# x3 is transposed ahead of the two projections of x2, and the first feed-forward product follows q and k

## The chip, the cores and the metric

One core of a Trainium2 chip runs the whole program. The metric is the device time of one execution in microseconds: 538.34 us is the median of three runs of the kernel before (538.12 to 538.63).

## The reference, cut to what matters

A batch of 128 x 128 item ids goes through three layers. The first gathers an embedding, a geographic and a visit feature for each id, projects each, applies gelu, fuses them, normalises over 64 features and adds a tenth of that to the embedding:

```
h = item_emb + 0.1 * layer_norm(gelu(cat @ w_fuse + b_fuse)) * (id != 0)
```

The second is attention with 4 heads of 16 over the 128 tokens of each row, on a normalised input (x2 below); the third is a feed-forward layer with 256 hidden units on another normalised input (x3 below), of which in each row only the 63 tokens of highest router weight are kept and scaled by that weight:

```
h = h + attention(layernorm(h))          # x2 = layernorm(h): q, k, v
h = h + keep63(w) * (gelu(layernorm(h) @ w1 + b1) @ w2 + b2)   # x3 = layernorm(h)
```

## The kernel before, in words

The 128 rows are worked on in 32 groups of four (`GB = 4`, `NG = 32`). One step `i` of a software pipeline does five stages for five different groups: `a = i + 2` (gather, first layer), `b = i + 1` (x2, q, k, v), `c = i` (scores, softmax), `e = i - 1` (attention output), `d = i - 2` (x3, feed-forward). Steps run from -2 to 33. Steps -2 to 3 and the last ones are written out; steps 4 to 29 are a hardware loop of 13 turns with two steps each (on VectorE and GpSimd the loop ends at step 27). From step 30 on there is no stage `a`, and steps 32 and 33 have neither `b` nor `c`.

Each engine carries out its own list of a step in the order in which it is written; an instruction whose semaphore is not up holds everything behind it on that engine. Nothing reorders the lists. What matters here, by engine and line:

- TensorE, stretch under study: x2's transposes (L900, bank 4), the transposes back of the attention values (L817), the transpose of the row maxima (L908, waits for VectorE's `max_ready`), q (L915), k (L920), x3's two transposes (L927, wait for `x3_ready`), the attention output's transposes (L760, wait for `o_ready`), the transposes of the first layer's `fused` (L941), the first feed-forward product (L951, eight matmuls, waits for ScalarE's copy `x3t_out`), v (L958), and the transposed scores (L826). Later in the step: the second feed-forward product (L784), the output projection (L774), the next gather's transposes (L842), scores (L863), and the first layer's products (L871 to L892), the first of which waits for VectorE's addition into `R` (L624).
- ScalarE: the copies and activations that follow these: `fused` (L430), `x2t` (L435), `max_t` (L439), `q_s` (L445), `x3t` (L451), `hid` (L457, a table load and two activations), `prob` (L464, a table load and four activations). In steps 32 and 33 it also scales parts of `Y` (L403), written between `q_s` and `x3t`.
- VectorE: the row maxima of heads 0 to 3 (L612; the last two follow each other), then x3 = c3 * rs3 (L529), the sums' reciprocals and `o` (L662, L665), `k_s` (L672), the statistics `st1` of the transposed `fused` (L507, wait for `ft_ready` of L941), `o_t` (L680, waits for L760), and from there the rest of the first layer up to `R` (L709), `st2`, `W` (L716), `Y` (L603), and at the head of the next step the addition of the attention output (L624) and both normalisations again.
- GpSimd raises the variances to -1/2 (L313), issues the gathers, and does the router product `xw` (L371). SyncE moves the transposed maxima `max_t` into a row of `q_s` by a DMA (L274).

In the last steps VectorE also picks the 63 best tokens (L557 to L576) behind `o_t` and `W`, and GpSimd and VectorE add the routed output and store it.

Of the kernel before, what the change touches and what calls it, by code (L numbers as in the profile page):

```python
# [33 lines left out]
ACT = mybir.ActivationFunctionType  # L34
AX = mybir.AxisListType.X

P = 128
D = 64
# [41 lines left out]
def build(nc, ids, table, packed, out):  # L80
    with ExitStack() as ctx:
# [8 lines left out]
        w = {n: wt[:, a:b] for n, (a, b) in COL.items()}  # L90
        wo_part = sb("wo_part", [P, 3, D], BF16)
        wo_rest = sb("wo_rest", [P, 2, D])
        ident = w["ident"]
# [47 lines left out]
        x3 = sb("x3", [P, GB, D])  # L141
        x3t = sb("x3t", [P, 2 * P])
# [14 lines left out]
        bank = [psum[:, n, :] for n in range(8)]  # L157
# [31 lines left out]
        def wait(eng, name, per, g, k=None, alone=False):  # L189

            k = per if k is None else k
            if type(g) is int:
                if g < 0:
                    return
                if g >= NG:
                    g, k = NG - 1, per
            eng.wait_ge(S[name], g * per + k)  # L200
            if alone and type(g) is not int:
                eng.sem_inc(passed, 1)

        def ends(eng, name, per, g, k=None, alone=False):

            if type(g) is int:
                wait(eng, name, per, g, k, alone)

        def on(g):

            return type(g) is not int or 0 <= g < NG
# [23 lines left out]
        def ffn_bank(d):  # L237

            return 1 if late(d + 1) else 6
# [155 lines left out]
        @block.scalar  # L395
        def _(act):
            def scale_routed(n):

                act.wait_ge(coef_ready, 1)
                wait(act, "y_ready", 1, TAIL // GB - 1)  # L400
                first, count = DVE_SUMS[n]
                for q in range(first, first + count):
                    last = act.activation(Y[:, q, :], Y[:, q, :], ACT.Copy, scale=coef[:, q:q + 1])  # L403
                last.then_inc(act_scaled, 1)

            act.wait_ge(consts_ready, 1)
            act.wait_ge(zeros_ready, 3)

            def step(i, odd, half):
                a, b, c, e, d = i + 2, i + 1, i, i - 1, i - 2  # L410
                if on(a):
                    wait(act, "gt_ready", 1, a)
                    act.activation(ig_in[:, :], bank[4][:, :], ACT.Copy).then_inc(S["gt_out"], 1)
                    wait(act, "vt_ready", 1, a)
                    act.activation(vi_in[0:GB * VD, :], bank[5][0:GB * VD, 0:P], ACT.Copy
                                   ).then_inc(S["vt_out"], 1)
                    wait(act, "ig_ready", 1, a)
                    act.activation(cat[:, :], bank[6][:, :], ACT.Gelu, bias=w["b_ig"]  # L418
                                   ).then_inc(S["cat_ready"], 1)
                    wait(act, "vi_ready", 1, a)  # L420
                    act.activation(catv[:, :], bank[7][:, 0:2 * P], ACT.Gelu, bias=w["b_vi"]
                                   ).then_inc(S["catv_ready"], 1)
                if on(e):
                    wait(act, "pv_ready", 1, e)
                    act.activation(pv_t[:, :], bank[5][:, :], ACT.Copy
                                   ).then_inc(S["pvt_out"], 1)
                if on(a):
                    wait(act, "fu_ready", 1, a)
                    ends(act, "ft_ready", 1, a - 1)
                    act.activation(fused[:, :], bank[6][:, 0:2 * P], ACT.Gelu, bias=w["b_fu"]  # L430
                                   ).then_inc(S["fused_ready"], 1)
                if on(b):
                    wait(act, "xt_ready", 1, b)
                    ends(act, "v_ready", 1, b - 1)
                    act.activation(x2t[:, :], bank[4][:, 0:2 * P], ACT.Copy).then_inc(S["x2t_ready"], 1)  # L435
                if on(c):
                    wait(act, "mt_ready", 1, c)
                    ends(act, "max_row_in", 16, c - 1)
                    act.activation(max_t[:, :], bank[0][0:GB * HEADS, 0:P], ACT.Copy  # L439
                                   ).then_inc(S["max_t_ready"], 1)  # L440
                if on(b):

                    wait(act, "q_ready", 2, b)
                    ends(act, "st_ready", HEADS, b - 2)
                    act.activation(by_row(q_s[1 - odd][:, :]), two_banks(Q_BANKS),  # L445
                                   ACT.Identity, bias=w["b_q"]).then_inc(S["qs_ready"], 1)
                if late(i):
                    scale_routed(ACT_SCALES[i - NG])
                if on(d):
                    wait(act, "x3t_ready", 1, d)  # L450
                    act.activation(x3t[:, :], bank[ffn_bank(d) + 1][:, 0:2 * P], ACT.Copy  # L451
                                   ).then_inc(S["x3t_out"], 1)
                if on(d):
                    ends(act, "f2_ready", 1, d - 1)
                    for m in range(2):
                        wait(act, "f1_ready", 4, d)
                        act.activation(by_row(hid[:, m, :]), two_banks((ffn_bank(d), ffn_bank(d) + 1), m),  # L457
                                       ACT.Gelu_apprx_tanh, bias=w["b_1"][:, m:m + 1]
                                       ).then_inc(S["hid_ready"], 1)
                for h in range(HEADS):  # L460
                    if on(c):
                        ends(act, "pv_ready", 1, c - 1)
                        wait(act, "st_ready", HEADS, c, h + 1)
                        act.activation(prob[:, :, h, :],  # L464
                                       bank[h].rearrange("p (b q) -> p b q", b=GB),
                                       ACT.Exp, scale=SCALE).then_inc(S["prob_ready"], 1)

            pipeline(act, step)


# [279 lines left out]
        def _(pe):  # L750
            pe.wait_ge(consts_ready, 1)
            pe.wait_ge(zeros_ready, 3)
            mm = nc.tensor.matmul
# [59 lines left out]
            def values_back(e):  # L813

                wait(pe, "pvt_out", 1, e)
                for s in range(GB):
                    last = mm(bank[5][:, s * P:(s + 1) * P], pv_t[:, s * P:(s + 1) * P], ident,  # L817
                              start=True, stop=True, is_transpose=True)
                last.then_inc(S["pb_ready"], 1)
# [11 lines left out]
            def step(i, odd, half):  # L831
                a, b, c, e, d = i + 2, i + 1, i, i - 1, i - 2
# [4 lines left out]
                if on(a):  # L837
# [3 lines left out]
                    for s in range(GB):  # L841
                        last = mm(bank[4][:, s * P:(s + 1) * P], G[odd][:, s, 0:2 * D], ident,  # L842
                                  start=True, stop=True, is_transpose=True)
                    last.then_inc(S["gt_ready"], 1)
                if on(a):
# [4 lines left out]
                       start=True, stop=True, is_transpose=True).then_inc(S["vt_ready"], 1)  # L850
                if on(c):
# [7 lines left out]
                    for at in range(GB):  # L859
                        tok = slice(at * P, (at + 1) * P)  # L860
                        for h in range(HEADS):
                            rows = slice(ROW * h, ROW * h + ROW)
# [40 lines left out]
                    last.then_inc(S["xt_ready"], 1)  # L903
                if on(e):
                    values_back(e)
                if on(c):
                    wait(pe, "max_ready", GB, c)
                    mm(bank[0][:, 0:P], neg_max[:, :], ident, start=True, stop=True,  # L908
                       is_transpose=True).then_inc(S["mt_ready"], 1)
# [11 lines left out]
                           start=True, stop=True, tile_position=(r * D, 0)  # L921
                           ).then_inc(S["k_ready"], 1)
                if on(d):
                    wait(pe, "x3_ready", 1, d)
                    ends(pe, "catv_ready", 1, d + 4)
                    for j in range(2):
                        last = mm(bank[ffn_bank(d) + 1][:, j * P:(j + 1) * P],  # L927
                                  x3[:, 2 * j:2 * j + 2, :].rearrange("p r d -> p (r d)"),
                                  ident, start=True, stop=True, is_transpose=True)
                    last.then_inc(S["x3t_ready"], 1)  # L930
                if on(e):
                    attention_t(e)
                if on(e) and late(i):
# [3 lines left out]
                if on(a):  # L937
# [3 lines left out]
                        last = mm(bank[5][:, n * P:(n + 1) * P], fused[:, n * P:(n + 1) * P],  # L941
                                  ident, start=True, stop=True, is_transpose=True)
                    last.then_inc(S["ft_ready"], 1)
                if on(d):

                    wait(pe, "x3t_out", 1, d)
                    ends(pe, "fused_ready", 1, d + 4)
                    for m in range(2):
                        for r in range(2):
                            rows = slice(r * D, r * D + D)  # L950
                            mm(bank[ffn_bank(d) + r][:, m * 2 * P:(m + 1) * 2 * P],  # L951
                               w["w_1"][rows, m * P:(m + 1) * P], x3t[rows, :],
                               start=True, stop=True, tile_position=(r * D, 0)
                               ).then_inc(S["f1_ready"], 1)
                if on(b):
                    wait(pe, "qs_ready", 1, b)
                    for j in range(2):
# [79 lines left out]
```

## Time and profile before

| | |
|---|---|
| median of 3 runs | 538.34 us |
| the profiled execution | 543.24 us, span 541.3 us |
| granted TensorE clock, mean | 0.945 of full speed |
| TensorE busy | 471.5 us, 87% of the span |
| VectorE busy | 436.1 us, 81% |
| ScalarE busy | 373.7 us, 69% |
| GpSimd busy | 344.2 us, 64% |

Busy time is time in which an instruction of the engine is under way. Matmuls are pipelined, and their ends are modelled, so that two groups that follow each other overlap in the rows; the distance from one start to the next is the better measure of what a group costs. A bracket at the end of a row gives the idle time of the engine just before it and what ended that time.

### The profile page before, as it was taken

How to read it: one execution, taken by the hardware profiler on the slowest of the kernel's cores; microseconds unless marked ns; L12 is line 12 of the kernel's file. 1: busy time of each engine (PE TensorE's matmuls, PEld its weight loads, DVE VectorE, ACT ScalarE, POOL GpSimd, SP SyncE). 2: the span in 40 equal slices, each digit the busy share in tenths (PEclk: the TensorE clock that was granted, in tenths of full speed). 3: DMA queues.
4: the chain of work that ended last, by engine and by line, in shares of the span. 5: the costliest groups of instructions: out<-in, count | busy, mean ns of one | idle time of the engine just before them, and what ended most of it. 6: DMA issues, size and time to landing. Idle time of an engine off the chain costs nothing.

```text
span 541.3 us, 16134 instructions
## 1 busy us (share of the span) xinstructions
PE 471.5 (87%) x5636; PEld 365.3 (67%) x5636; DVE 436.1 (81%) x1657; ACT 373.7 (69%) x630; POOL 344.2 (64%) x410
## 2 busy tenths in 40 slices
PE   0677799999999999999999999999998999977753
PEld 0455676777777777777777777777776777755642
DVE  1256768888898888888888888888987889868787
ACT  0325657877888888787777777778887787734630
POOL 5466556667767667777777666776776767321564
PEclk9999989999999999999999999999999999978555
DMA  3111111111111111111111111111111111000344
GB/s 106 23 25 24 25 27 25 22 17 20 21 19 24 24 24 24 24 24 24 24 24 24 23 20 21 18 20 21 18 24 24 24 24 24 1 2 4 79 116 116
DMA packets 23716, 15.80 MB, mean 29 GB/s; under 512 B 18832, under 2 KB 21520, under 8 KB 23568
## 3 DMA queue, kind: packets, MB, share of 16 engines
q0 software_dynamic: 6144, 9.97, 13.0%
q1 hardware_dynamic: 17552, 5.58, 3.8%
q8 instruction: 11, 0.18, 0.1%
q14 instruction: 9, 0.07, 0.0%
HBM read 11.08 MB, written 4.19 MB: 28 GB/s over the span
## 4 chain that ended last, share of the span: by engine, by line
DVE 39%; PE 23%; issue 19%; POOL 9%; ACT 4%; DVEq 3%; DMA 2%; POOLq 0%; ACTq 0%; SPq 0%
DVE st L507 7%; DVE neg_max L612 7%; POOL rs L313 5%; DVE mv L514 5%; PE psum L915 4%; DVE s L529 4%; PE psum L920 3%; DVE rm L704 2%; ACT prob L464 2%; PE psum L927 2%; DVE R L709 2%; POOL G L305 2%; PE psum L863 2%; DVE x L529 2%; PE psum L871 2%
## 5 line engine op out<-in xcount | busy, mean ns | idle before, releaser
L313 POOL TENSOR_TENSOR rs<-ve,minus_half 128x4 f32<-128x4 f32 x96 | 101.0, 1052 | 107.8 <-DVE ve L517 107.3
L305 POOL DMA_INDIRECT G<-table,idx x128 | 125.2, 978 | 40.3 <-issue 36.6
L612 DVE TENSOR_REDUCE neg_max<-psum 128x4 f32<-128x512 f32 x128 | 84.1, 680 | 3.8 <-PE psum L863 3.8
L784 PE MATMUL psum<-wt,hid 128*128 128x64 f32 x512 | 68.8, 291 | 1.6 <-ACT hid L457 1.6
L784 PEld LDWEIGHTS psum<-wt,hid 128*128 128x128 f32 x512 | 64.5, 205 | 5.5 <-ACT hid L457 2.0
L464 ACT ACTIVATE prob<-psum 128x512 f32<-128x512 f32 x128 | 66.1, 603 | 1.9 <-PE psum L826 1.6
L863 PE MATMUL psum<-k_s,q_s 32*128 32x128 f32 x1024 | 39.4, 292 | 12.4 <-ACT prob L464 12.4
L863 PEld LDWEIGHTS psum<-k_s,q_s 32*128 32x128 f32 x1024 | 33.6, 194 | 19.8 <-issue 14.0
L672 DVE TENSOR_SCALAR k_s<-psum,wt 128x512 f32<-128x512 f32 x32 | 24.0, 751 | 26.9 <-PE psum L920 26.9
L457 ACT ACT_TABLE_LOAD x31 | 39.8, 1283 | 8.5 <-PE psum L951 8.1
L464 ACT ACT_TABLE_LOAD x32 | 41.1, 1283 | 5.7 <-PE psum L826 5.2
L457 ACT ACTIVATE hid<-psum,wt 128x512 f32<-128x512 f32 x64 | 40.5, 683 | 5.4 <-PE psum L951 5.0
L507 DVE BATCH_NORM_STATS2 st<-R 128x6 f32 (+1 forms) x256 | 39.2, 216 | 5.3 <-DVE R L709 3.2
L871 PE MATMUL psum<-ig_in,wt 128*128 128x512 f32 x64 | 38.1, 679 | 6.2 <-DVE R L624 3.3
L951 PE MATMUL psum<-x3t,wt 64*128 64x256 f32 x256 | 40.1, 436 | 1.0 <-ACT x3t L451 0.2
L826 PE MATMUL psum<-q_s,k_s 32*128 32x128 f32 x1024 | 38.2, 285 | 1.6 <-DMA q_s<-max_t 0.9
L418 ACT ACT_TABLE_LOAD x30 | 38.5, 1283 | 0.5
L418 ACT ACTIVATE cat<-psum,wt 128x512 f32<-128x512 f32 x32 | 22.0, 687 | 24.3 <-PE psum L871 24.3
L430 ACT ACTIVATE fused<-psum,wt 128x256 f32<-128x256 f32 x32 | 15.2, 474 | 32.8 <-PE psum L892 32.8
L826 PEld LDWEIGHTS psum<-q_s,k_s 32*128 32x128 f32 x1024 | 31.8, 187 | 6.3 <-DMA q_s<-max_t 1.9
L808 PE MATMUL psum<-prob,V 128*32 128x128 f32 x1024 | 36.0, 283 | 0.0
L514 DVE BATCH_NORM_AGGREGATE mv<-st 128x2 f32<-128x6 f32 x384 | 35.4, 153 | 0.2
(112 smaller groups left out, 1072.7 us busy)
## 6 DMA issues: line engine op xcount, KB each, us to landing
out<-R SPq DMA_DIRECT2D x11, 256.0 KB, 2.9
G<-table,idx POOLq DMA_INDIRECT x128
wt<-packed SPq DMA_DIRECT2D x1, 1028.0 KB, 5.2
out<-R SPq DMA_DIRECT2D x2, 512.0 KB, 4.1
q_s<-max_t SPq DMA_DIRECT2D x32, 8.0 KB
out<-R SPq DMA_DIRECT2D x2, 128.0 KB, 2.6
ids_sb<-ids SPq DMA_DIRECT2D x1, 64.0 KB, 1.9
```

Of the source, the lines that this page charges most:

```text
L305: pool.indirect_dma_start(G[par][:, b, :], None, table, bass.IndirectOffsetOnAxis(ap=idx[par][:, b:b + 1], axis=0),).then_inc(gathered[par ...
L313: pool.tensor_tensor(rs[:, :], ve[:, :], minus_half[:, :], ALU.pow).then_inc(S[dst], 1)
L418: act.activation(cat[:, :], bank[6][:, :], ACT.Gelu, bias=w["b_ig"]).then_inc(S["cat_ready"], 1)
L457: act.activation(by_row(hid[:, m, :]), two_banks((ffn_bank(d), ffn_bank(d) + 1), m), ACT.Gelu_apprx_tanh, bias=w["b_1"][:, m:m + 1]).then_ ...
L464: act.activation(prob[:, :, h, :], bank[h].rearrange("p (b q) -> p b q", b=GB), ACT.Exp, scale=SCALE).then_inc(S["prob_ready"], 1)
L507: last = dve.bn_stats(st[:, b, :], src(b))
L514: last = dve.bn_aggr(mv[:, b, :], st[:, b, :])
L612: dve.tensor_reduce(neg_max[:, GB * h:GB * h + GB], bank[h].rearrange("p (b k) -> p b k", b=GB), AX, ALU.max, negate=True).then_inc(S["max ...
L784: last = mm(bank[ffn_bank(d) + 1][:, s * D:(s + 1) * D], hid[:, m, slot(s)[0]], w["w_2"][:, m * D:(m + 1) * D], start=(m == 0), stop=(m == 1))
L826: last = mm(bank[h][:, tok], k_s[odd][rows, tok], q_s[odd][rows, tok], start=True, stop=True, tile_position=(ROW * h, 0))
L863: last = mm(bank[h][:, tok], q_s[odd][rows, tok], k_s[odd][rows, tok], start=True, stop=True, tile_position=(ROW * h, 0))
L871: mm(bank[6][:, :], w["w_ig"], ig_in[:, :], start=True, stop=True).then_inc(S["ig_ready"], 1)
```

## The change

Two groups of TensorE's list are moved up, and one copy of ScalarE's. Nothing is added or removed.

```
 # ScalarE
 max_t copy (waits mt_ready)
+if on(d):
+    wait(act, "x3t_ready", 1, d)
+    act.activation(x3t, bank[ffn_bank(d) + 1][:, 0:2 * P], ACT.Copy) -> x3t_out
 q_s (waits q_ready)
 if late(i): scale_routed(...)
-x3t copy

 # TensorE
 x2's transposes; values_back(e)
+if on(d):
+    wait(pe, "x3_ready", 1, d)
+    ends(pe, "catv_ready", 1, d + 4)
+    x3's two transposes -> x3t_ready
 transpose of neg_max (waits max_ready)
 q, k (wait x2t_ready)
-x3's two transposes
+if on(d):
+    wait(pe, "x3t_out", 1, d)
+    ends(pe, "fused_ready", 1, d + 4)
+    first feed-forward product, 8 matmuls -> f1_ready
 attention_t(e)
 if late: project(e); in step 33 ffn_second(NG - 2)
 if on(a): transposes of fused -> ft_ready
-first feed-forward product
 v (waits qs_ready)
```

## Rows read from the trace of the kernel before

**Rows 1.** The page's chain that ended last: shares of the span by engine.

```profile
DVE 39%; PE 23%; issue 19%; POOL 9%; ACT 4%; DVEq 3%; DMA 2%; POOLq 0%; ACTq 0%; SPq 0%
```

**Rows 2.** The chain in order of time, step 15: start, duration, work.

```profile
261.33 1.21 DVE neg_max L612 x2
...
264.95 0.62 DVE st L507 x4
```

**Rows 3.** Timeline of TensorE, step 15 and the next: start, duration, line, output and input.

```profile
262.59 0.33 PE L908 MATMUL psum<-wt,neg_max 128*128 128x128 f32 x1
262.85 0.70 PE L915 MATMUL psum<-x2t,wt 64*128 64x256 f32 x4
263.38 0.60 PE L920 MATMUL psum<-x2t,wt 64*128 64x256 f32 x4
263.91 0.44 PE L927 MATMUL psum<-wt,x 128*128 128x128 f32 x2
264.19 0.39 PE L760 MATMUL psum<-ident_bf,o 128*128 128x128 bf16 x4
264.41 0.39 PE L941 MATMUL psum<-wt,fused 128*128 128x128 f32 x2
264.82 1.13 PE L951 MATMUL psum<-x3t,wt 64*128 64x256 f32 x8
265.89 0.71 PE L958 MATMUL psum<-wt,x2t 128*128 128x128 f32 x4
...
270.78 1.17 PE L863 MATMUL psum<-k_s,q_s 32*128 32x128 f32 x32 [0.22 <-ACT prob L464]
272.14 1.10 PE L871 MATMUL psum<-ig_in,wt 128*128 128x512 f32 x2 [0.19 <-DVE R L624]
```

**Rows 4.** Timeline of VectorE, step 15.

```profile
261.25 1.28 DVE L612 TENSOR_REDUCE neg_max<-psum 128x4 f32<-128x512 f32 x2
262.45 0.41 DVE L529 TENSOR_TENSOR x<-c,rs 128x256 f32<-128x256 f32 x1
...
264.05 0.75 DVE L672 TENSOR_SCALAR k_s<-psum,wt 128x512 f32<-128x512 f32 x1 [0.57 <-PE psum L920]
```

**Rows 5.** Who waited for whom: us in total, times, longest.

```profile
DVE neg_max L612 <- PE psum L863: 3.8, 5, 1.7
```

**Rows 6.** Timeline of ScalarE, step 15.

```profile
262.95 0.27 ACT L439 ACTIVATE max_t<-psum 16x128 f32<-16x128 f32 x1 [0.32 <-PE psum L908]
263.62 0.69 ACT L445 ACTIVATE q_s<-psum,wt 128x512 f32<-128x512 f32 x1 [0.40 <-PE psum L915]
264.38 0.38 ACT L451 ACTIVATE x3t<-psum 128x256 f32<-128x256 f32 x1
```

**Rows 7.** Timeline of TensorE, line 908 in steps 4 and 28.

```profile
104.31 0.27 PE L908 MATMUL psum<-wt,neg_max 128*128 128x128 f32 x1
...
450.96 0.33 PE L908 MATMUL psum<-wt,neg_max 128*128 128x128 f32 x1
```

**Rows 8.** Timeline of VectorE, reciprocals of steps 3, 4 and 29.

```profile
89.28 0.26 DVE L662 RECIPROCAL rsum<-psum 128x16 f32<-128x16 f32 x1 [0.56 <-PE psum L817]
...
104.51 0.26 DVE L662 RECIPROCAL rsum<-psum 128x16 f32<-128x16 f32 x1 [0.71 <-PE psum L817]
...
465.11 0.26 DVE L662 RECIPROCAL rsum<-psum 128x16 f32<-128x16 f32 x1 [0.39 <-PE psum L817]
```

**Rows 9.** Timelines of TensorE (step 31) and ScalarE (step 32).

```profile
496.69 2.08 PE L951 MATMUL psum<-x3t,wt 64*128 64x256 f32 x8
...
510.22 3.92 ACT L403 ACTIVATE Y<-Y,coef 128x64 f32<-128x64 f32 x16
```

**Rows 10.** Timeline of VectorE, step 25, the scale of the first normalisation.

```profile
413.06 0.52 DVE L704 TENSOR_TENSOR rm<-rs,valid 128x4 f32<-128x4 f32 x1 [1.81 <-POOL rs L313]
```

**Rows 11.** Timeline of TensorE, waits of steps 2 and 26.

```profile
66.18 2.09 PE L863 MATMUL psum<-k_s,q_s 32*128 32x128 f32 x32 [2.31 <-ACT prob L464]
...
417.43 1.10 PE L871 MATMUL psum<-ig_in,wt 128*128 128x512 f32 x2 [1.01 <-DVE R L624]
```

More of the change, by code:

```diff
@@ L440, in step @@
                                    ).then_inc(S["max_t_ready"], 1)
+                if on(d):
+                    wait(act, "x3t_ready", 1, d)
+                    act.activation(x3t[:, :], bank[ffn_bank(d) + 1][:, 0:2 * P], ACT.Copy
+                                   ).then_inc(S["x3t_out"], 1)
                 if on(b):
@@ L448, in step @@
                     scale_routed(ACT_SCALES[i - NG])
[L449 to L452, printed above, removed]
                 if on(d):
@@ L905, in step @@
                     values_back(e)
+                if on(d):
+                    wait(pe, "x3_ready", 1, d)
+                    ends(pe, "catv_ready", 1, d + 4)
+                    for j in range(2):
+                        last = mm(bank[ffn_bank(d) + 1][:, j * P:(j + 1) * P],
+                                  x3[:, 2 * j:2 * j + 2, :].rearrange("p r d -> p (r d)"),
+                                  ident, start=True, stop=True, is_transpose=True)
+                    last.then_inc(S["x3t_ready"], 1)
                 if on(c):
@@ L923, in step @@
                 if on(d):
[L924 to L930, printed above, removed]
+                    wait(pe, "x3t_out", 1, d)
+                    ends(pe, "fused_ready", 1, d + 4)
+                    for m in range(2):
+                        for r in range(2):
+                            rows = slice(r * D, r * D + D)
+                            mm(bank[ffn_bank(d) + r][:, m * 2 * P:(m + 1) * 2 * P],
+                               w["w_1"][rows, m * P:(m + 1) * P], x3t[rows, :],
+                               start=True, stop=True, tile_position=(r * D, 0)
+                               ).then_inc(S["f1_ready"], 1)
                 if on(e):
@@ L943, in step @@
                     last.then_inc(S["ft_ready"], 1)
[L944 to L954, printed above, removed]
                 if on(b):
```

## The prediction, made before the changed kernel was run

> **What bounds the kernel now.** I read the page's chain of waits first, then the same chain in order of time in the steady stretch, then the timelines of TensorE, VectorE and ScalarE over two steps, and last the list of who waited for whom. The page's chain spends more on VectorE than on any other engine [rows 1]. In order of time it shows a ring with one short visit to TensorE: VectorE's last two maxima end at 262.54; TensorE then does the maxima's transpose, q, k, x3's transposes, the attention output's transposes and those of `fused` [rows 3]; VectorE resumes at 264.95 with `st1` and stays the chain's owner, but for one power on GpSimd, until the next maxima [rows 2]. The reader is to see two things. First, the visit, 264.95 - 262.54 = 2.41 us, is the only part of a step in which VectorE has run out of work: it idles 0.57 us ahead of `k_s`, and `k_s` ends at 264.80, just as `fused` comes back [rows 2, 4]. So `k_s` leaves no cover for a later `fused`. Second, the opposite wait hardly exists: VectorE waited for the scores only 3.8 us in all, in 5 places [rows 5], while TensorE waits for VectorE at L871 [rows 3]. TensorE's 87% of busy time is therefore not the bound in the stretch. Steps 4 to 28 begin at a distance of (450.96 - 104.31) / 24 = 14.44 us [rows 7].
>
> **The change, part by part.** All that is moved lies in that visit, or beside it.
>
> *x3's transposes ahead of the maxima's.* VectorE writes x3 behind its last maxima: it ends at 262.45 + 0.41 = 262.86, against 261.25 + 1.28 = 262.53 for the maxima [rows 4]. TensorE takes its list in order, so the maxima's transpose, which started at 262.59, now stands behind a wait for x3, with q, k and everything after them. This wait costs 262.86 - 262.53 = 0.33 us. The two transposes themselves take 264.19 - 263.91 = 0.28 us from start to start [rows 3]; they now stand ahead of L908 instead of behind k, so for `fused` this is no change. For `k_s` it is 0.33 + 0.28 = 0.61 us later.
>
> *The feed-forward product ahead of the transposes of the attention output and of `fused`.* Its eight matmuls take 265.89 - 264.82 = 1.07 us from start to start [rows 3]. Before, they stood behind `fused`; now `fused` stands behind them: 1.07 us on the ring.
>
> *Whether the copy of x3 is in time.* Count from the start T of x3's transposes. L908 starts at T + 0.28, q at + 0.54, k at + 1.07, and the product could start at + 1.60 (the distances 0.26, 0.53 and 0.53 of rows 3). ScalarE starts `max_t` 0.36 us after L908, at + 0.64; the copy follows its 0.27 us at + 0.91 and ends at + 1.29 with its own 0.38 [rows 3, 6]. That is 0.3 us ahead of need, so I take nothing for it; without this cover it would add what it is late by. `q_s` wants q at q's start + 0.77 (263.62 - 262.85), T + 1.31, and so is not held up by the copy either [rows 3, 6]. `max_t` leaves for SyncE's DMA 0.61 us later, and the transposed scores on the same TensorE list start 1.39 us later less the 1.07 us that no longer lie between `fused` and v; VectorE does not wait for what comes of them [rows 5].
>
> So a step of the stretch is longer by 0.33 + 1.07 = 1.40 us. VectorE would idle about 0.57 + 0.61 = 1.2 us ahead of `k_s` and some 0.8 us ahead of `st1`, and nothing behind can give it back, since from `st1` to x3 VectorE's list is dense. What is gained lies off the ring: `hid` and `prob` no longer stand behind `fused`, so TensorE reaches L871 earlier with respect to VectorE and waits there for `R` (0.19 us now [rows 3]) about 1.07 + 0.2 us longer.
>
> *Bounds for one step.* Below: 0.33, if the product were hidden (VectorE's idle 0.57 us [rows 4] taken as slack). Above: 1.40 plus 0.4 us, the copy's whole length on the path. I take 1.40, since each of its two terms is a distance of rows on the ring.
>
> *The sum.* Steps 5 to 28: 24 x 1.40 = 33.6. Steps 2, 3, 4 and 29 have both stages too, but there VectorE waits for TensorE at the reciprocal, by 0.56, 0.71 and 0.39 us in three of them [rows 8], so the ring is not tight: 4 x 1.40 - 1.66 = 3.9 (between 0 and 5.6). The end, steps 30 to 33, has no `fused`. In step 30 the feed-forward path is the longer one and gains some 0.4 us (k to product without the other transposes). In step 31 `o_t`, on which the choice of the 63 tokens follows, is behind L760, and that now behind the product: 2.08 us at the slower clock that TensorE has there [rows 9], and about 1 us for L908, `max_t` and the copy ahead of it (0.28 + 0.27 + 0.38 and hand-overs [rows 3, 6]): 3.1. In step 32 again L760 behind the product, 2.1, and at the same time the scaling of Y (3.92 us [rows 9]) behind the copy, which comes to 0.4 after the 2 us are counted: 2.5. In step 33 the product moves ahead of a wait for coefficients that is long in any case: 0. The end makes -0.4 + 3.1 + 2.5 = 5.2 (0 if VectorE and GpSimd had slack there, 7 if both waits add in full). One thing comes back: in step 25 VectorE waits 1.81 us for GpSimd's power, late in its own list [rows 10]; VectorE arrives there 1.40 us later in the new order, so of this wait 1.4 goes.
>
> 33.6 + 3.9 + 5.2 - 1.4 = 41.3 us. Against the profiled execution's 543.24 us this gives 584.5; that execution stands 4.9 us above the median of the runs, and I add the same 41.3 to the median: 538.34 + 41.3 = 579.6, rounded to 579.5.
>
> **The rivals.**
>
> *A: the product is hidden, the x3 wait alone counts.* 28 x 0.33 = 9 us and nothing at the end: 547. For it speaks VectorE's idle time ahead of `k_s`; against it that `k_s` ends within 0.15 us of `st1`'s start, so that `fused` ends the wait [rows 2, 4].
>
> *B: faster.* The ring that really sets the step goes through ScalarE: product, table load, `hid`, table load, `prob`, scores L863, first layer, `fused`. The product would start 1.60 us after T instead of 264.82 - 262.59 = 2.23 us after L908, 0.63 us earlier: 28 x 0.63 = 17.6 us, 521. It decides if TensorE's first product L871 is held by the scores ahead of it and not by `R`. Against it: L871's wait for VectorE in the steady step [rows 3] and VectorE's 3.8 us [rows 5]. For it: L863's own wait for `prob`, 0.22 us [rows 3], and the first steps, where VectorE idles at the reciprocal [rows 8].
>
> *C: TensorE's clock falls in each step.* TensorE would wait about 1.5 us ahead of L871 and some 0.5 us for x3. After a wait of 2.31 us the scores took 2.09 us in place of 1.17, that is the clock was at 1.2 and not 2.4 GHz; after one of 1.01 us L871 still took the 1.10 us of the steady step [rows 3, 11]. The new wait lies between. At the slower clock the product takes 2.08 us in place of 1.13 [rows 3, 9], 0.84 more; if TensorE's whole visit from T to `fused`, 2.9 us by the distances above, ran so, a step would cost 0.84 x 2.9 = 2.4 us more: 24 x 2.4 = 59, 638. The Trainium skill, "TensorE: Matmul & The Clock Gate", section "A second HAM failure mode: psum-queue depth-cycling", says that frequent short idle stretches between groups of matmuls can make the clock swing between its two levels; by that the 638 would be the time, by the row with 1.01 us it would not.
>
> *D: the copy of x3 is late.* ScalarE's list is in order, and the copy now waits behind `max_t`; if it costs 0.4 us a step, 28 x 0.4 = 11 us more: 591.
>
> **How the numbers follow.** The forecast has 0.78, with its own range 572 to 586 (0.15 us a step either way is 3.6; the early and last steps 2 to 5). A and what lies between it and the forecast 0.08, B 0.04, no change 0.02 (A with all of it hidden), C 0.04, D 0.04. A range of 567 to 588 leaves out B, C, no change, most of A and part of D. 0.2% of 538 us is 1.1 us, about what a measurement of this kernel can tell from no change; by these cases faster has 0.04, the same 0.02, slower 0.94.
>
> **What would show it.** In the changed kernel: x3's transposes start within 0.1 us of the end of x3 on VectorE, with a wait for it; L951 follows k without idle time (with idle time it is D); VectorE waits about 1.2 us ahead of `k_s` and then again 0.8 us ahead of `st1`, for L941; L871 waits over 1 us for `R`; the distance of L908 is 15.8 us where it was 14.4; in step 31 the token choice starts about 3 us later after the last maxima. The prediction is wrong if the distance of L908 in the stretch is below 15.4 or above 16.2, if VectorE's wait for `fused` is not there, or if TensorE's matmuls of the stretch take the times of the slower clock.

## The result and the profile after

The changed kernel takes 571.38 us (median of 10 runs, 568.88 to 574.59) against 538.48 us for the kernel before on the same chips (median of 10): ratio 1.0596, 95% interval 1.0563 to 1.0629. That is 30.3 to 33.9 us slower; 41.3 had been forecast. The time lies inside the stated 567 to 588 us, and 0.6 us below the 572 to 586 that the forecast had as its own. The profiled execution of the changed kernel took 568.98 us, 2.4 us under its median, with a span of 566.9 us.

The page's chain that ended last, shares of the span by engine, changed kernel:

```profile
DVE 41%; issue 23%; PE 16%; POOL 15%; DVEq 3%; DMA 1%; ACT 1%; POOLq 0%; ACTq 0%
```

VectorE leads it as in [rows 1]. The distances of the maxima's transpose (now L916) say how much a step has grown. TensorE's timeline, steps 4 and 28:

```profile
100.54 0.27 PE L916 MATMUL psum<-wt,neg_max 128*128 128x128 f32 x1
...
473.80 0.27 PE L916 MATMUL psum<-wt,neg_max 128*128 128x128 f32 x1
```

(473.80 - 100.54) / 24 = 15.55 us a step, against 14.44 in [rows 7]. Both means hold the long step 25 of [rows 10]; around step 16 two steps in a row take 15.52 us on average, where they took 14.37. TensorE's timeline in step 16 of the changed kernel, the counterpart of [rows 3] (start, duration, line, output and input; in brackets the idle time before and what ended it):

```profile
286.56 0.44 PE L910 MATMUL psum<-wt,x 128*128 128x128 f32 x2 [0.49 <-DVE x L529]
286.84 0.27 PE L916 MATMUL psum<-wt,neg_max 128*128 128x128 f32 x1
287.04 0.70 PE L923 MATMUL psum<-x2t,wt 64*128 64x256 f32 x4
287.58 0.60 PE L928 MATMUL psum<-x2t,wt 64*128 64x256 f32 x4
...
288.01 1.03 PE L938 MATMUL psum<-x3t,wt 64*128 64x256 f32 x8
288.97 0.40 PE L760 MATMUL psum<-ident_bf,o 128*128 128x128 bf16 x4
289.20 0.39 PE L952 MATMUL psum<-wt,fused 128*128 128x128 f32 x2
...
296.93 1.10 PE L871 MATMUL psum<-ig_in,wt 128*128 128x512 f32 x2 [1.00 <-DVE R L624]
```

VectorE in the same step, the counterpart of [rows 2, 4]:

```profile
284.90 1.28 DVE L612 TENSOR_REDUCE neg_max<-psum 128x4 f32<-128x512 f32 x2
286.10 0.41 DVE L529 TENSOR_TENSOR x<-c,rs 128x256 f32<-128x256 f32 x1
...
288.25 0.75 DVE L672 TENSOR_SCALAR k_s<-psum,wt 128x512 f32<-128x512 f32 x1 [1.11 <-PE psum L928]
289.75 0.62 DVE L507 BATCH_NORM_STATS2 st<-psum 128x6 f32<-128x64 f32 x4 [0.75 <-PE psum L952]
```

The reader is to see how the visit to TensorE has grown. x3 ends at 286.51 and its transposes start at 286.56: TensorE has waited for x3, with the maxima (ready at 286.18) behind. Then come q, k and the feed-forward product without a gap, and only then `fused`. VectorE, which idled 0.57 us in this place, idles 1.11 us for k and 0.75 us more for `fused`; the second wait is all but new, since between `k_s` and `st1` there had been 0.15 us (264.80 to 264.95 [rows 2, 4]). From x3's end to `st1` it is 289.75 - 286.51 = 3.24 us; before it was 264.95 - 262.86 = 2.09. The difference, 1.15 us, is what a step has grown by (15.52 - 14.37). TensorE pays with idle time of its own, 1.00 us ahead of L871, where it waits for `R`, and 0.76 us ahead of the transposed scores (L826).

Who waited for whom on VectorE over the whole execution (us in total, times, longest):

```profile
DVE k_s L672 <- PE psum L928: 40.4, 32, 4.2
DVE st L507 <- PE psum L952: 32.3, 29, 11.8
...
DVE neg_max L612 <- PE psum L863: 2.9, 5, 1.1
```

Of the 29 waits for `fused`, 28 are those of steps 2 to 29, 0.63 to 0.75 us each; the longest, 11.8 us, is in the first microseconds of the program, and the kernel before has it too. The wait for the scores is as small as in [rows 5]. The row of the stretch from 105 to 460 us gives its length, then the busy time of TensorE's matmuls, its weight loads, VectorE, ScalarE and GpSimd, then the granted clock (1.00), the DMA's share and GB/s. The clock did not fall:

```profile
105.00:460.00 355.00, 304.37 (x4028) 247.39 (x4025) 289.15 (x1117) 262.91 (x434) 232.40 (x275) 1.00 0.13 20
```

ScalarE's timeline, the counterpart of [rows 6]:

```profile
287.15 0.27 ACT L439 ACTIVATE max_t<-psum 16x128 f32<-16x128 f32 x1 [0.94 <-PE psum L916]
287.32 0.36 ACT L443 ACTIVATE x3t<-psum 128x256 f32<-128x256 f32 x1
287.82 0.69 ACT L449 ACTIVATE q_s<-psum,wt 128x512 f32<-128x512 f32 x1
```

The copy ends at 287.68, 0.33 us ahead of the product.

### The profile page after: what moved, and what is told of

Same layout as the page of the kernel before. It is cut to its first block, busy times and chain, and to the rows that moved or that the text cites. A ratio compares the mean times of both kernels' runs of the same rounds, so it can differ in the third digit from the quotient of the medians.

```text
span 566.9 us, 16134 instructions
## 1 busy us (share of the span) xinstructions
PE 452.3 (80%) x5636; PEld 362.4 (64%) x5636; DVE 435.0 (77%) x1657; ACT 372.9 (66%) x630; POOL 345.0 (61%) x410
## 4 chain that ended last, share of the span: by engine, by line
DVE 41%; issue 23%; PE 16%; POOL 15%; DVEq 3%; DMA 1%; ACT 1%; POOLq 0%; ACTq 0%
DVE st L507 7%; DVE neg_max L612 7%; POOL rs L313 7%; POOL G L305 6%; DVE mv L514 5%; DVE s L529 4%; PE psum L938 4%; DVE x L529 3%; PE psum L923 3%; DVE rm L704 3%; DVE R L709 2%; PE psum L910 2%; PE psum L928 2%; PE psum L760 2%; DVE ve L517 1%
## 5 line engine op out<-in xcount | busy, mean ns | idle before, releaser
L871 PE MATMUL psum<-ig_in,wt 128*128 128x512 f32 x64 | 36.2, 647 | 26.8 <-DVE R L624 24.9
L826 PE MATMUL psum<-q_s,k_s 32*128 32x128 f32 x1024 | 38.1, 284 | 22.9 <-issue 21.3
L826 PEld LDWEIGHTS psum<-q_s,k_s 32*128 32x128 f32 x1024 | 32.6, 187 | 28.3 <-issue 23.0
L507 DVE BATCH_NORM_STATS2 st<-psum 128x6 f32<-128x64 f32 x128 | 19.9, 218 | 32.3 <-PE psum L952 32.3
L938 PE MATMUL psum<-x3t,wt 64*128 64x256 f32 x256 | 36.0, 403 | 1.6 <-ACT x3t L443 1.6
```

The source lines that it names most:

```text
L507: last = dve.bn_stats(st[:, b, :], src(b))
L826: last = mm(bank[h][:, tok], k_s[odd][rows, tok], q_s[odd][rows, tok], start=True, stop=True, tile_position=(ROW * h, 0))
L938: mm(bank[ffn_bank(d) + r][:, m * 2 * P:(m + 1) * 2 * P], w["w_1"][rows, m * P:(m + 1) * P], x3t[rows, :], start=True, stop=True, tile_pos ...
```

## The experiments

Theory: a step is a ring through VectorE with one visit to TensorE, and it grows by what is put into that visit. Rivals were, in turn, that the wait for x3 is the main cost, that the copy's place does not matter, and that another engine's path sets the step. Experiments 1 to 4 take the change apart by its two moves and by its place in the program.

**1. x3's transposes and the copy early, the product at its old place.**

```
 # the changed kernel
-first feed-forward product behind k
 transposes of fused
+first feed-forward product
 v
```

> Only x3's transposes and the copy are moved up; the feed-forward product stays behind the transposes of fused. Ring theory (a step grows by what is put between x3's end and fused): only the wait for x3 is left, 0.27 to 0.33 us a step, step 14.65 to 14.70 us, 545 to 549 us in all. Rival, the wait for x3 in front of the maxima, q and k is the main cost: nearly the whole loss stays, 565 us or more. On the product's own length: if it is short in the changed kernel (0.96 us to the next group, 1.07 before) because its input is there in time, it is 0.96 here too; if it is short because it follows k, it is 1.07 here.

Measured: 547.66 us, ratio 1.0177 (1.0123 to 1.0231). TensorE and, below the dots, VectorE in this kernel:

```profile
291.00 0.60 PE L928 MATMUL psum<-x2t,wt 64*128 64x256 f32 x4
291.54 0.40 PE L760 MATMUL psum<-ident_bf,o 128*128 128x128 bf16 x4
291.77 0.39 PE L941 MATMUL psum<-wt,fused 128*128 128x128 f32 x2
292.09 1.13 PE L951 MATMUL psum<-x3t,wt 64*128 64x256 f32 x8
293.15 0.71 PE L958 MATMUL psum<-wt,x2t 128*128 128x128 f32 x4
...
291.68 0.75 DVE L672 TENSOR_SCALAR k_s<-psum,wt 128x512 f32<-128x512 f32 x1 [1.12 <-PE psum L928]
292.34 0.61 DVE L507 BATCH_NORM_STATS2 st<-psum 128x6 f32<-128x64 f32 x4
```

The wait for `fused` has gone while that for k stays, and the maxima's transposes stand 14.69 us apart, 0.32 more than before in the same stretch (14.37): the x3 wait, as the ring theory has it. So this wait is a quarter of the loss and the product the rest, 15.52 - 14.69 = 0.83 us a step. The product takes 293.15 - 292.09 = 1.06 us here, as before, although its copy was long there; with k directly ahead it took 288.97 - 288.01 = 0.96. An early input alone does not make it short; it has to follow k without a gap as well (experiment 5 has k ahead and a gap).

**2. The product early, x3's transposes at their old place.**

```
 # the kernel before
 x3's two transposes
+first feed-forward product
 transposes of the attention output, of fused
-first feed-forward product
```

> Only the feed-forward product is moved up, right behind x3's transposes at their old place; the copy stays behind q_s. Ring theory: the product (about 1.0) and the wait for the copy (about 0.4, no longer beside other matmuls) both stand ahead of fused: about 1.6 us a step, step 16.0, 578 to 586 us, more than the whole change. Rival, the wait for x3 is the main cost: it is not there, so 540 to 548 us.

Measured: 587.62 us, ratio 1.0899 (1.085 to 1.0948), a step 16.09 us. The product on TensorE, and `st1` on VectorE:

```profile
297.59 1.13 PE L938 MATMUL psum<-x3t,wt 64*128 64x256 f32 x8 [0.47 <-ACT x3t L451]
...
299.43 0.62 DVE L507 BATCH_NORM_STATS2 st<-psum 128x6 f32<-128x64 f32 x4 [1.86 <-PE psum L952]
```

That is 1.6 us above the expected 578 to 586. Half of the change is worse than the whole: the product now stands in the visit together with its wait for the copy. The rival, which gave 540 to 548, falls. Within the change, x3's early transposes and the copy's earlier place buy the copy its time.

**3. and 4. The change in the hardware loop alone, and in the written-out steps alone.**

```
 # 3: steps 4 to 29 in the new order, the others as before
+if on(d) and type(i) is not int:  (new place)
+if on(d) and type(i) is int:      (old place)
 # 4: the two conditions exchanged
```

> The change in steps 4 to 29 (the hardware loop) alone, the written-out steps as before. If the loss is 1.14 us in each loop step as the distances in the two profiles say, 27 to 29 us: 565.5 to 567.5 us. If the written-out steps cost the 7 us of my sum, this is 571.4 - 7 = 564 us.

Measured: 568.67 us, ratio 1.0543 (1.0484 to 1.0602), 29.3 us by the ratio, just above the 27 to 29 that the distances gave; steps 4 to 28 stand 15.56 us apart, as in the whole change.

> The change in the written-out steps (2, 3, 30 to 33) alone, the loop as before. By my sum (about 2 early, 5.2 at the end) 545.5 us. If the end is cheaper, as the two profiles' distances from step 29 on suggest (about 2), 540 to 541.5 us.

Measured: 542.86 us, ratio 1.0063 (1.0036 to 1.009), that is 1.9 to 4.9 us. Loop and rest add up to the whole loss (29.3 + 3.4 = 32.7). The time lies between the two expected, 540 to 541.5 and 545.5: the written-out steps cost half of the 7 us that the sum had for them.

**5. The changed kernel with the copy left behind q_s.**

```
 # ScalarE
-x3t copy
 q_s
+x3t copy
```

> The changed kernel with ScalarE's copy of x3 left behind q_s, as before the change. Ring theory: the product then waits for q_s and the copy, about 0.9 us a step after k, all of it ahead of fused: step 16.4 us, 26 steps, 592 to 596 us. Rival, the copy's place doesn't matter to VectorE: 571 us.

Measured: 599.98 us, ratio 1.1115 (1.1075 to 1.1154), a step 16.46 us, 0.94 more than in the changed kernel. The product on TensorE:

```profile
287.66 1.14 PE L938 MATMUL psum<-x3t,wt 64*128 64x256 f32 x8 [0.66 <-ACT x3t L451]
288.73 0.40 PE L760 MATMUL psum<-ident_bf,o 128*128 128x128 bf16 x4
```

This is what rival D of the prediction describes, at more than twice its price of 0.4 us a step, as here the copy waits for `q_s` too: a late copy goes onto the ring in full. The 0.3 us of cover that the prediction counted was real, and moving the copy was needed. From step 29's maxima to the end this kernel takes 83.0 us, where the changed one took 78.5 and 80.5; the expected 592 to 596, made up of 26 steps, leave that out. The product takes 288.73 - 287.66 = 1.07 us: k is directly ahead of it in the list, but the wait stands between.

**6. The changed kernel with the maxima's transpose ahead of x3's again.**

```
+transpose of neg_max
 x3's two transposes
-transpose of neg_max
 q, k
```

> The changed kernel with the transpose of the maxima ahead of x3's transposes again, so that TensorE does it while VectorE is still writing x3. Ring theory: 0.20 us a step of the wait for x3 is filled with that work, k_s and fused come 0.20 us earlier: step 15.3 us, 26 steps, 566 us. Rival, the 0.33 us is not a wait on the ring but a cost of the transposes themselves: 571 us.

Measured: 568.37 us, ratio 1.0539 (1.0507 to 1.0572), a step 15.42 us.

```profile
286.34 0.33 PE L908 MATMUL psum<-wt,neg_max 128*128 128x128 f32 x1 [0.15 <-DVE neg_max L612]
286.68 0.44 PE L914 MATMUL psum<-wt,x 128*128 128x128 f32 x2
287.05 0.70 PE L923 MATMUL psum<-x2t,wt 64*128 64x256 f32 x4
```

The transpose fits into the wait, but only 0.10 of the 0.20 us comes back (15.52 to 15.42): from x3's transposes to q it is now 0.37 us, where x3's transposes and the maxima's together took 0.48. Half of the expectation missed; it agrees with neither 566 nor 571 well.

**7. and 8. The kernel before with the transposes of fused moved up.** If the visit is the bound, what leaves it must be a gain.

```
 # 7                                   # 8
 k                                      k
+transposes of fused                    x3's two transposes
 x3's two transposes                   +transposes of fused
 transposes of the attention output     transposes of the attention output
-transposes of fused                   -transposes of fused
```

> The kernel before with one group moved: the transposes of fused right behind k, ahead of x3's transposes. Ring theory: fused is back 0.5 us earlier, so that k_s ends the wait instead, about 0.15 us earlier than st1 started, and the product starts 0.2 us later. If VectorE's ring still sets the step: 14.37 - 0.15 = 14.2 us, 534 to 535.5 us. Rival, ScalarE's path through the product, hid and prob is the next bound and takes the 0.2 us: 538 us or a little more.

Measured: 538.07 us, ratio 0.9978 (0.9956 to 0.9999). The step is the 14.2 us that the ring theory gives (14.24 on average around step 16), but the time is the rival's: of the 2.8 us that steps 4 to 28 save in the profile, some 1.2 are left in the timed runs. Where the rest goes is not shown.

> The kernel before with the transposes of fused ahead of those of the attention output: they swap places, and nothing else moves. Ring theory: st1 could start 0.22 us earlier, but k_s ends only 0.15 us earlier than st1 started: step 14.2 us, 26 steps, 534 to 535.5 us. Rival, something else on VectorE or GpSimd sets the step: 538.5 us.

Measured: 536.9 us, ratio 0.994 (0.992 to 0.996), a step 14.26 us: some 3 us faster than the kernel before, though above the expected 534 to 535.5. VectorE in experiment 8:

```profile
286.60 0.75 DVE L672 TENSOR_SCALAR k_s<-psum,wt 128x512 f32<-128x512 f32 x1 [0.56 <-PE psum L920]
287.26 0.62 DVE L507 BATCH_NORM_STATS2 st<-psum 128x6 f32<-128x64 f32 x4
```

`st1` follows `k_s` with no gap: of 0.22 us that `fused` came earlier, 0.11 is won, and then `k_s` ends the wait.

**9. Experiment 7 with k ahead of q.**

```
+k
 q
-k
+transposes of fused
```

> The kernel before with k ahead of q and the transposes of fused right behind q: k_s and fused both come back about 0.5 us earlier, but q_s, the copy of x3 and with them hid and prob come about 0.4 us later. If VectorE's ring stays the bound: step 13.9 us, 527 us. If ScalarE's path (13.95 us a step where VectorE did not bind before, at the change from step 28 to 29) takes over with its 0.4 us: step 14.3 us, 536 to 538 us, and VectorE then waits for the scores (L863) in each step.

Measured: 539.46 us, ratio 0.9996 (0.9975 to 1.0018), no change; a step is 14.24 us around step 16, 0.13 less than before. Where the timed runs lose what those steps save is not shown. TensorE:

```profile
290.37 1.13 PE L951 MATMUL psum<-x3t,wt 64*128 64x256 f32 x8 [0.28 <-ACT x3t L451]
...
296.32 1.17 PE L863 MATMUL psum<-k_s,q_s 32*128 32x128 f32 x32 [0.22 <-ACT prob L464]
297.43 1.13 PE L871 MATMUL psum<-ig_in,wt 128*128 128x512 f32 x2
```

Here rival B's ring appears. L871 no longer waits for `R`; TensorE waits for the copy and for `prob` instead. So ScalarE's path is the next bound, by this step 0.1 to 0.2 us below VectorE's. The second half of the expectation did not come true: VectorE does not wait for the scores in each step (6.1 us in all), but in small pieces elsewhere.

**10. and 11. A second profile of either kernel, unaltered.**

> The changed kernel unaltered, for a second profile: the steps' distances (15.55 us from step 4 to 28) and the end (78.5 us from step 29's maxima on) should come again; what differs between its runs should lie ahead of step 4 or in the last steps, where TensorE's clock is not steady.

> The kernel before unaltered, for a second profile: 14.44 us a step from step 4 to 28 and 76.4 to 76.8 us from step 29's maxima on should come again; step 2's maxima should come at 70 to 72 us, as in the other profiles, and not at 74.6 us.

The distances from step 4 to 28 came again: 15.57 and 14.44 us. Step 2's maxima came at 71.79 us in the kernel before, where its first profile had 74.64; it took 543.24 us, the second 540.27. The 3 us are TensorE's clock: after the wait of [rows 11], from 66.0 to 71.0 us, the granted clock was 0.50 in the first profile, and in the second it stayed at 1.00 after the same wait:

```profile
66.12 1.17 PE L863 MATMUL psum<-k_s,q_s 32*128 32x128 f32 x32 [2.32 <-ACT prob L464]
```

From step 29's maxima to the end the kernel before took 76.39 and 76.28 us, the changed one 78.46 and 80.48. The difference between the last two is TensorE's clock, 0.9 us ahead of step 31 (the scores took 2.09 us in the second profile and 1.17 in the first) and 1.2 us in it. Step 31's product and, below the dots, VectorE's wait in front of `o_t`, from the first profile and then from the second:

```profile
519.52 1.13 PE L938 MATMUL psum<-x3t,wt 64*128 64x256 f32 x8 [0.62 <-ACT x3t L443]
...
521.03 0.42 DVE L680 COPY o_t<-psum 128x512 bf16<-128x512 bf16 x1 [2.10 <-PE psum L760]
```

```profile
520.97 2.08 PE L938 MATMUL psum<-x3t,wt 64*128 64x256 f32 x8 [0.62 <-ACT x3t L443]
...
523.63 0.42 DVE L680 COPY o_t<-psum 128x512 bf16<-128x512 bf16 x1 [3.25 <-PE psum L760]
```

The first ran at 2.4 GHz (granted clock 1.00), the second at 1.2 (0.50), with the same kernel.

## Why the prediction was right or wrong

The direction, the place and the mechanism held: the visit to TensorE, the wait for x3 in front of the maxima, the product in front of `fused`, the new idle time on VectorE (1.2 and 0.8 us forecast, 1.11 and 0.75 found), the copy in time, the longer wait at L871 (1.00 us, where about 1.5 was forecast). The 0.8 us came out so well by luck: with the 0.15 us that lay between `k_s` and `st1` before, the forecast's own terms give 1.40 + 0.15 - 0.61 = 0.94. Of its signs two missed: a step is 15.5 us and not 15.8, and step 31 lost less than 3 us (1.4 and 2.6 in the two profiles). Apart from the wait for x3 its terms were all too large, and the range was wide enough to hold that. The sum was 41.3, and the profiles' own stretches give 29.5 to 31.6, inside the timed 30.3 to 33.9 for the most part:

| stretch | forecast | in the profiles |
|---|---|---|
| steps 4 to 28, 24 distances | 33.6 - 1.4 = 32.2 | 24 x (15.55 - 14.44) = 26.6 |
| steps 2 to 4 and 28 to 30 | 3.9 | 0.15 + 0.69 + 1.3 = 2.1 |
| step 30's maxima to the end | 5.2 | 0.8 and 2.8 |

*The term for the eight matmuls, 1.07 us on the ring, was mis-sized.* It was a distance at the old place, behind 128-row transposes. With the same work behind k, the product costs the ring 0.83 us: k to the product takes 0.43 us where k to a transpose took 0.53, and the product itself 0.96, together 0.86; `k_s` had held `st1` back by 0.03 us in experiment 1, which leaves the 0.83. The weight loads point to the reason. First the changed kernel, then experiment 1, TensorE's load row of the product:

```profile
287.79 0.84 PEld L938 LDWEIGHTS psum<-x3t,wt 64*128 64x128 f32 x8
```

```profile
292.08 0.73 PEld L951 LDWEIGHTS psum<-x3t,wt 64*128 64x128 f32 x8 [0.17 <-issue]
```

Behind k the first load starts at 287.79, 0.22 us ahead of the first matmul (288.01) and beside k's last ones; behind the transposes it starts with its matmul, 292.08 and 292.09, after idle time. In experiment 5, where the wait for the copy lies between k and the product, it starts with its matmul too, at 287.66, and the product takes 1.07 us. The Trainium skill, "TensorE: Matmul & The Clock Gate", section "Step-by-step: what each phase is for", says that the engine draws a weight load ahead of running matmuls where their row groups do not conflict; these rows agree: k's and the product's matmuls occupy 64 rows each, in turn the upper and the lower half. So in these rows the matmuls keep the order of TensorE's list, and the loads run ahead of it. That this overlap is the whole of the difference is argued from the rows. Of 1.40 us a step 1.15 came; 0.25 us times 24 is 6 of the 9.2 us by which the sum missed the timed 32.1.

*The x3 wait was sized right*: 0.33 forecast, 0.32 in experiment 1.

*"One thing comes back", the slow power of GpSimd in step 25, was 1.4 and is 0.8*: the distance from step 25 to 26 was 15.97 - 14.37 = 1.60 us above its neighbours before and is 16.35 - 15.52 = 0.83 after.

*The steps on either side of the stretch were mis-sized*, 3.9 for 2.1 (of it 15.23 - 13.91 = 1.3 from step 29's maxima to step 30's, where the product of step 29 lies). The prediction took only VectorE's idle time at the reciprocal as slack there. In steps 2 to 4 TensorE set the pace with its own waits for ScalarE, 0.71 and 0.45 us for `prob` and 0.98 for `hid` before, and the earlier product starts that path earlier: from step 3 to 4 the distance even falls, from 15.23 to 14.95 us.

*The end was 5.2 and is 0.8 to 2.8.* Step 30 gave back up to 1.4 us (from its maxima to step 31's 14.96 and 15.89 us, where the kernel before took 16.37 and 16.01) where 0.4 was forecast. Step 31's 3.1 had the slower clock in it; with the faster one it is 1.4 (x3's end to `o_t`: 1.33 us before, 521.03 - 518.30 = 2.73 after), with the slower one 2.6 (523.63 - 519.74 = 3.89 in the second profile). Step 32 lost what was forecast in front of `o_t`, but 1.0 us came back: VectorE's addition that follows took 2.23 us before and 1.22 after.

```profile
514.17 2.23 DVE L597 TENSOR_TENSOR R<-R,Y 128x1024 f32<-128x1024 f32 x1 [0.47 <-ACT Y L403]
```

```profile
540.73 1.22 DVE L597 TENSOR_TENSOR R<-R,Y 128x1024 f32<-128x1024 f32 x1 [0.39 <-ACT Y L403]
```

Before, GpSimd's addition (514.06 to 515.32) ran beside it; after, GpSimd was done at 539.54. That GpSimd's addition held VectorE's up is read from these rows, not tested; GpSimd's own took 1.26 us in both profiles.

Of the rivals, A (the wait for x3 alone, 547) is what experiment 1 measured for that half, 547.66 us, and so is not the whole. C, the falling clock, did not come: the stretch kept a granted clock of 1.00 with waits of 0.5, 0.76 and 1.0 us in every step. By the page of the Trainium skill that is named there 638 us was possible; the measurement decides, for waits of this size. Nor does the row that C started from give a rule: after waits of 2.3 us the same scores ran at the upper level in the second profile of the kernel before. D was avoided by the copy's move (experiment 5 has its price), and B's ring is real but lies below VectorE's in the stretch (experiment 9).

What stays open: the timed difference's centre, 32.1 us by the ratio, is 0.5 to 2.6 us above the profiles' stretches. The timed runs show no stages, and the changed kernel's runs spread over 5.7 us; the clock of the last steps, which differed between its two profiles, is the likeliest place.

## What to carry to other kernels

Find the engine whose list is dense, then the visit in which it waits for another, and judge every reordering by what it puts into that visit: here 0.32 + 0.83 us a step were added to it to relieve a path that had slack, and taking one small group out of it (experiment 8) gained 0.6%. An instruction moved up brings its own wait with it, for all that stands behind it on an in-order list. The length of a group of small matmuls depended here on the group ahead of it and on whether it followed without a gap: size it from a row with the same neighbour, or bound it by both.

## What the hardware showed that was not expected

Eight matmuls on 64 rows took 0.96 us directly behind others on 64 rows, and 1.06 us behind 128-row transposes or 1.07 us behind the same 64-row matmuls after a wait of 0.66 us, at the same clock. In the same step of the same kernel TensorE ran at 2.4 GHz in one execution and at 1.2 in another, worth 1.2 us in step 31 of the changed kernel and 3 us ahead of step 2 of the kernel before. Waits of 0.5, 0.76 and 1.0 us in each step of 15.5 us left the clock at its upper level. VectorE's addition of 128x1024 took 2.23 us beside an addition on GpSimd and 1.22 us alone.
